# Biases of six groups moved two by two, and tables of scales stored 128 times

### Which function is being tuned?

```python
x = x + _L0_xattn_ref(_layernorm(x), ctx_4096, mask, position_bias, ln_weight, w_q, w_k, w_v, w_out)
x = x + _L0_ffn_ref(_layernorm(x), Wg, Wu, Wd, ag, au, ad)

def _L0_xattn_ref(...):
    x = _rmsnorm(hidden_states, ln_weight)
    h_q, h_k, h_v = x @ w_q.T, key_value @ w_k.T, key_value @ w_v.T   # 32 heads of 128
    score = jnp.einsum('bqhd,bkhd->bhqk', h_q, h_k) + position_bias[None]
    score = softmax(jnp.where(m, score, -jnp.inf)); score = jnp.where(m, score, 0.0)
    attn = jnp.einsum('bhqk,bkhd->bqhd', score, h_v).reshape(b, lq, H * DH)
    return hidden_states + attn @ w_out.T

def _L0_ffn_ref(...):
    gate = jnp.einsum('bsh,ih->bsi', x, Wg) * ag
    up = jnp.einsum('bsh,ih->bsi', x, Wu) * au
    return jnp.einsum('bsi,hi->bsh', silu(gate) * up, Wd) * ad
```

### What was edited?

The biases of groups 2 to 7 lie in memory as three pairs, each row of a pair twice as long (4 KB), and are loaded by three transfers of 512 KB into two adjoining buffers, behind k3, k5 and k7; those of groups 0 and 1 are loaded as before. A pair waits until both of its buffers are free, and both groups of a pair wait for its one semaphore. `ag` and `ad` are stored with 128 equal rows in memory and loaded row by row. The bytes moved are the same.

```diff
-BIAS_BEHIND = [("v", 1), ("v", 2), ("k", 3), ("k", 4), ("k", 5), ("k", 6), ("k", 7), ("v", 7)]
+BIAS_BEHIND = [("v", 1), ("v", 2), ("k", 3), ("k", 5), ("k", 7)]
...
-        bm = [sb(f"bias{i}", [P, HG, S]) for i in range(BIAS)]
+        bm_rows = [sb(f"bias_rows{i}", [P, 2 * HG * S]) for i in range(BIAS // 2)]
+        bm = [bm_rows[i // 2][:, i % 2 * HG * S:(i % 2 + 1) * HG * S].rearrange("p (h n) -> p h n", n=S) for i in range(BIAS)]
...
+        def bias_landed(g):
+
+            with_it = g if g < 2 else g - g % 2
+            return bias_in[with_it % BIAS], 16 * (with_it // BIAS + 1)
+
...
-            def load_bias(g):
+            def load_bias(n):
+                if n < 2:
+                    sp.dma_start(bm_rows[0][:, n * HG * S:(n + 1) * HG * S], bias_first[n]).then_inc(bias_in[n], 16)
+                    return
+                g = 2 * (n - 1)
                 if g >= BIAS:
-                    sp.wait_ge(masked, g - BIAS + 1)
-                sp.dma_start(flat(bm[g % BIAS]), bias[g]).then_inc(bias_in[g % BIAS], 16)
+                    sp.wait_ge(masked, g + 1 - BIAS + 1)
+                sp.dma_start(bm_rows[g % BIAS // 2][:, :], bias[n - 2]).then_inc(bias_in[g % BIAS], 16)
...
-                    sp.dma_start(ad_sb[:, :], ad.rearrange("(o n) -> o n", o=1).broadcast_to([P, D])).then_inc(ad_in, 16)
+                    sp.dma_start(ad_sb[:, :], ad).then_inc(ad_in, 16)
...
-                    sp.dma_start(ag_sb[:, :], ag.rearrange("(o n) -> o n", o=1).broadcast_to([P, FF]))\
-                        .then_inc(ag_in, 16)
+                    sp.dma_start(ag_sb[:, :], ag).then_inc(ag_in, 16)
...
-                pool.wait_ge(bias_in[g % BIAS], 16 * (g // BIAS + 1))
+                pool.wait_ge(*bias_landed(g))
...
-        "bias": a("L0_xattn_position_bias").reshape(G, HG, S, S).transpose(0, 2, 1, 3).reshape(G, S, HG * S),
+        "bias_first": bias[0:2],
+        "bias": bias[2:].reshape(G // 2 - 1, 2, S, HG * S).transpose(0, 2, 1, 3).reshape(G // 2 - 1, S, 2 * HG * S),
...
-        "ag": a("L0_ffn_ag"),
-        "ad": a("L0_ffn_ad"),
+        "ag": np.broadcast_to(a("L0_ffn_ag"), (P, FF)),
+        "ad": np.broadcast_to(a("L0_ffn_ad"), (P, D)),
```

More of the change, by code:

```diff
@@ L122, with program @@
            2, 1, 1, 3, 1]
-def program(nc, begin, begin_x, bias, pairs, wq, wk, wv, wo, wgu, wgu_last, wd, wd_last, wd_end, ag, ad, out):
+def program(nc, begin, begin_x, bias_first, bias, pairs, wq, wk, wv, wo, wgu, wgu_last, wd, wd_last, wd_end, ag, ad, out):
     f32 = mybir.dt.float32
@@ L536, in add_mask @@
             def add_mask(g):
-                dve.wait_ge(bias_in[g % BIAS], 16 * (g // BIAS + 1))
+                dve.wait_ge(*bias_landed(g))
                 if g == 0:
@@ L990 @@
     full = (len(FB) - 1) * D
+    bias = a("L0_xattn_position_bias").reshape(G, HG, S, S).transpose(0, 2, 1, 3).reshape(G, S, HG * S)
     first_k = a("L0_xattn_w_k")[0:PAIR * GW].reshape(PAIR, GW, DC, P).transpose(2, 3, 0, 1).reshape(DC, P, PAIR_WIDTH)
```

### What does the profiler show before the change?

How to read it: one execution, slowest core, us unless ns; L and a number is a source line. 1 busy time by engine, 2 the same in 40 slices (tenths; PEclk the granted TensorE clock), 3 DMA queues, 4 the chain that set the end, 5 groups by cost and what they waited for, 6 DMA issues and landing times.

```text
span 156.7 us, 2266 instructions; the slowest of 8 cores (154.9 to 156.7 us)
## 1 busy us (share of the span) xinstructions
PE 149.6 (95%) x809; PEld 126.2 (81%) x809; DVE 125.2 (80%) x154; ACT 118.7 (76%) x214; POOL 16.6 (11%) x24
## 2 busy tenths in 40 slices
PE   6799799999999999999999999999999999999993
PEld 6699379768988888888888888898888878888872
DVE  0103506997997999999989699989998988899994
ACT  3101116899899999998998999999988977868820
POOL 1005003000510050021300400004000003000000
PEclk9999999999999999999999999999999999999999
DMA  4999999999999999999999999999999999998101
GB/s 93 271 295 295 322 331 342 332 317 338 349 318 358 314 337 335 318 336 316 326 354 338 334 320 341 330 326 351 322 330 321 288 309 317 353 230 207 62 0 67
DMA packets 8041, 46.01 MB, mean 294 GB/s; under 512 B 896, under 2 KB 1152, under 8 KB 3424
## 3 DMA queue, kind: packets, MB, share of 16 engines
q1 hardware_dynamic: 8032, 45.89, 91.3%
HBM read 45.62 MB, written 0.26 MB: 293 GB/s over the span
## 4 chain that ended last, share of the span: by engine, by line
DMA 60%; DVE 22%; ACT 8%; issue 5%; SPq 3%; ACTq 0%; DVEq 0%
DMA raw<-in_wgu 16%; DMA raw<-in_wo 15%; DMA first<-in_wv 15%; DMA raw<-in_wq 14%; DVE w_lo L533 10%; ACT w_hi L378 4%; DVE w_lo L529 3%; ACT pr L414 2%; SPq L305 2%; SPq L296 1%; DVE bias L673 1%; DVE first L700 1%; DVE nrm L559 1%; ACT v L391 1%; DVE bias L664 1%
## 5 line engine op out<-in xcount | busy, mean ns | idle before, releaser
L533 DVE TENSOR_TENSOR w_lo<-raw,w_hi 128x1024 fp32r<-128x1024 f32 (+1 forms) x52 | 62.3, 1233 | 9.8 <-ACT w_hi L378 9.7
L378 ACT ACTIVATE w_hi<-raw 128x1024 fp32r<-128x1024 f32 (+1 forms) x52 | 51.8, 1033 | 7.3 <-DMA raw<-in_wv 2.4
L723 PE MATMUL bank<-w_hi,cT_hi 128*128 128x512 f32 x56 | 22.8, 408 | 0.0
L723 PE MATMUL bank<-w_hi,cT_lo 128*128 128x512 f32 x56 | 21.9, 391 | 0.0
L343 POOL TENSOR_TENSOR bias<-bias,maskadd 128x512 f32<-128x512 f32 x8 | 12.3, 1539 | 82.1 <-DMA bias<-in_bias 82.1
L533 DVE TENSOR_TENSOR w_lo<-first,w_hi 128x1024 fp32r<-128x1024 f32 x16 | 19.8, 1268 | 1.4 <-ACT w_hi L378 1.3
L723 PE MATMUL bank<-w_hi,xT_hi 128*128 128x512 f32 (+1 forms) x52 | 20.5, 395 | 0.0
L723 PE MATMUL bank<-w_hi,xT_lo 128*128 128x512 f32 (+1 forms) x52 | 19.3, 381 | 0.0
L378 ACT ACTIVATE w_hi<-first 128x1024 fp32r<-128x1024 f32 x16 | 16.4, 1056 | 1.8 <-DMA first<-in_wk 0.7
L723 PE MATMUL bank<-w_lo,cT_hi 128*128 128x512 f32 x56 | 15.2, 390 | 0.0
L723 PE MATMUL bank<-w_hi,at_hi 128*128 128x512 f32 x36 | 14.6, 405 | 0.0
(11 more groups left out here) (96 smaller groups left out, 233.2 us busy)
## 6 DMA issues: line engine op xcount, KB each, us to landing
raw<-in_wq SPq DMA_DIRECT2D x7, 1024.0 KB, 24.1
raw<-in_wo SPq DMA_DIRECT2D x7, 1024.0 KB, 22.9
raw<-in_wv SPq DMA_DIRECT2D x6, 1024.0 KB, 22.0
raw<-in_wk SPq DMA_DIRECT2D x4, 1024.0 KB, 23.3
bias<-in_bias SPq DMA_DIRECT2D x8, 256.0 KB, 23.2
first<-in_wv SPq DMA_DIRECT2D x2, 1024.0 KB, 22.2
first<-in_wk SPq DMA_DIRECT2D x2, 1024.0 KB, 23.6
first<-in_wgu SPq DMA_DIRECT2D x2, 1024.0 KB, 22.3
```

Of the source, the lines that this page charges most:

```text
L378: act.activation(part_of(w_hi, item, piece), part_of(raw, item, piece), ACT.Copy, scale=scale)\
L533: dve.tensor_tensor(part_of(w_lo, item, piece), part_of(raw, item, piece), part_of(w_hi, item, piece), ALU.subtract).then_inc(lo_ready, 1)
L723: return pe.matmul(dst, stationary[part][0:rows, c, :], chunk_of(ring, item, c, cols), start=first, stop=last)
```

### How long did it take before?

| what | value |
|---|---|
| time, median of 3 runs | 158.46 us (158.21 to 158.92) |
| time of the profiled execution | 158.53 us |
| its span, slowest core | 156.7 us (cores from 154.9) |
| PE, DVE, ACT, POOL busy | 149.6, 125.2, 118.7, 16.6 us |
| DMA | 46.01 MB, mean 294 GB/s |
| packets | 8041; under 512 B 896, under 2 KB 1152, under 8 KB 3424 |
| chain that ended last | DMA 60%, DVE 22%, ACT 8% |
| from issue to landing: a bias, `ag`, `ad` | 23.2, 24.4, 22.8 us |

### Did it help?

Run time stayed within half a per cent, up by 0.49%.

In 20 runs of each kernel the changed one took 159.30 us at the median, the one before 158.79 us. The ratio is 1.0049, 95% interval 1.0028 to 1.0071: slower by about half a per cent. These two medians are of all 20 runs; the runs in which the cores of one die were held at a lower granted clock (some 177 us) are left out of every ratio and of every time further down.

A forecast was written before the change was run, and what follows sets the result against it. It took TensorE and the DMA engines as both nearly full, so a DMA gain alone is worth little. 158.46 - 0.2 (tables) + 0.1 (moved biases) = 158.36, about 158.3 us, between 157.3 and 159.3.

The forecast's parts named there:

- The bound: From 110 to 118 us DMA share is 0.99 and TensorE busy 7.97 of 8 us; a DMA gain alone earns little.
- the 0.1 us for what the change moves: At k3, bias bytes delay the q and k weights behind them by 0.79 us; a stall of 0.1 us at worst.
- The rival: Early bias eats the margin of q3, o2 or q7; TensorE stalls 0.79 us once, giving 159.2 us; slower had 0.24.
- the later weights: Weights behind k3 land 0.79 us later; of 3.1 us before TensorE's use the first split takes about 1, so it fits.
- the wait of the last pair for the fourth masked group: From 63.42 us the queue stands still for 3.6 us; some 22 us of work lie in it, so it doesn't run dry.
- The tables: Near the gate's table, reads without repeated rows return at most 1.07 us of DMA time; 0.2 us taken as gain.
- The longer bias rows: Bias transfers of twice the size were given nothing that counts, as stretches with small bias rows run as fast.

### Why was the prediction wrong?

**Main cause.** The changed kernel is slower because GpSimd adds the mask to the biases of groups 2 and 3 one right after the other, as soon as the pair has landed, and both adds lie under the two splits of k3 (the k weights of group 3) and the normalisation that VectorE makes from about 42 us on. VectorE then takes 3.4 to 4.6 us for the splits in place of 2.4 to 3.2, and where they take only 3.4, 1.58 us in place of 0.75 for the normalisation. TensorE gets the probabilities of group 1 about 0.84 us later: from its first product of the values of group 0 to its first turn of these probabilities it takes 8.10 us for 7.26, means of eight cores. TensorE is nearly full from there to the end, so that comes out at the end: the ratio is 1.0049. With the second add alone held back, the transfers as changed, the kernel took 157.36 us against 158.37 of the changed and 157.46 of the one before on the same chip. With two adds put under the splits in the kernel before, no transfer moved, it took 158.35 us. Of these 0.9 us some 0.6 are in that stretch (7.86 us for 7.26); where the rest lies was not followed.

What puts the adds so late is in part open. With the two biases sent one behind the other, each with its own semaphore, the stretch was 7.36 us (mean of the six cores at full clock); with the first add also made to wait for both landings it was 8.03. So in the trace it is the joint landing. In the times it is not separated from the place in the queue: without the wait two runs took 158.18 and 158.59 us, with it the median is 158.64, and the kernel before took 157.26.

**The bound was read rightly.** I said that TensorE and the DMA are both nearly full and that a stall of TensorE is never won back. In the changed kernel the chain that ended last is TensorE for 67% of the span, from 49.24 us to nearly the end.

**The step that failed: the 0.1 us for what the change moves.** I forecast a little faster (158.3 us), and it became slower. For the moved biases I followed the transfers (bytes, order, when a buffer comes free) and not the work that a landing sets off. GpSimd was 11% busy and stood in no term of the sum. But its adds start when a bias lands, they are not free to VectorE, and a joint landing both delays the first add by the second's bytes and puts the second right behind it. In place of 0.1 us the move cost 0.84. The trace of the kernel before had the sign of it, core 7:

```profile
24.79 1.27 POOL L343 TENSOR_TENSOR bias<-bias,maskadd 128x512 f32<-128x512 f32 x1 [9.37 <-DMA bias<-in_bias]
...
55.97 1.96 POOL L343 TENSOR_TENSOR bias<-bias,maskadd 128x512 f32<-128x512 f32 x1 [12.27 <-DMA bias<-in_bias]
...
56.90 1.58 DVE L559 SCALAR_TENSOR_TENSOR pr<-pr,some,rinv 128x512 f32<-128x512 f32 x1
```

One add took 1.27 us and another 1.96, and the normalisation that met the second took 1.58 us, where one alone takes 0.75. I passed over it.

**The rival had the number and not the cause.** "The early bias eats the margin of q3, TensorE stalls 0.79 us" gave 159.2 us, and 159.30 was measured. The bias does eat some of the margin: ScalarE waited 0.27 to 1.00 us for q3 on four of eight cores, where before one core did. But TensorE waited for VectorE alone, and with the bias bytes where the change puts them and only the second add held, ScalarE still waited on three cores and the stretch was 7.25 us on every core. That the two times agree is chance: 0.79 us was the time of 256 KB at 334 GB/s, and 0.84 us is what VectorE lost beyond its slack.

**The slack was there, for the transfers.** I allowed 0.1 us for the later weights and judged the wait of the last pair for the fourth masked group harmless. The runs show no cost of either: the queue stood still from 63.4 to 66.8 us, and the way from the probabilities of group 1 to the second turn of x is 81.14 us for 80.97. The 0.17 us more are not the transfers': with two adds put under the splits and no transfer moved it is 81.10 us, and with the transfers moved and the second add held 80.86.

**The tables: faster to load, and worth nothing.** I put 0.2 us down for them, and this term missed too. The table of the gate landed 21.0 us after its issue for 24.4, `ad` 18.1 for 22.8, and the rate from 118 to 124 us rose from 292 to 318 GB/s, all on core 7. In the changed kernel the way from the second turn of x to the end is 0.17 us shorter (27.68 us for 27.85), but that is not the tables: with two adds under the splits and the tables of one row it is 27.68 us as well, and on one chip it was 27.62 us with the tables alone changed and 27.65 and 27.66 in two kernels that kept them. The time says the same: with two adds under the splits and the one-row tables it was 158.35 us, in the changed kernel beside it 158.37. With the tables alone changed the ratio is 1.0016 (0.9976 to 1.0056).

**The longer bias rows** brought no rate: from 60 to 80 us core 7 moved 329 GB/s before and after.

**The chance was set too low.** I gave slower 0.24. TensorE was full, and VectorE's slack in that stretch was about a microsecond: one more add behind the first cost it some 1.1 us, and that mostly passed unseen; two adds right under the splits cost it 1.76 us (4.12 for 2.36), and that did not. I now think that in such a kernel a shift in the order of work is more likely to cost than to gain.

### What carries over to other kernels?

Ask of every transfer that is merged or moved what its landing starts, on which engine, and what runs beside it then. An engine that is 11% busy can slow the one next to it: here two adds that lie apart fit into slack, while the same two back to back under two splits of VectorE cost 0.84 us. If transfers must be joined, hold the second piece of work back with a wait on something later; here two lines gave the time back. And where the tensor engine is full, look for no gain from a faster DMA: 318 GB/s for 292 around the table of the gate earned nothing that the runs show.

### What did the runs show of the hardware that was not expected?

**VectorE and GpSimd take turns.** A split of k3 (two inputs in SBUF) takes 1.22 us alone, an add of GpSimd on 128x512 with both inputs in SBUF 1.30. With two adds under two splits, from 40.78 to 45.40 us, all four took 4.62 us; one after another they would be 2 x 1.30 + 2.36 = 4.96. So hardly anything overlapped. VectorE's add of a PSUM bank and a bias is different: on core 0 of the kernel before it took 0.68 us at 41.73, and GpSimd's add of 41.97 to 43.27, which lay over it, took 1.30, both as they do alone. The Trainium skill, "SBUF — State Buffer", section "Who interferes with whom", says that a VectorE instruction with two SBUF inputs contends with a GpSimd instruction that reads SBUF, and one with at most one SBUF input, outside the two-port modes, does not; the trace agrees in both halves (4.12 us for 2.36, and 0.68 us unchanged). The Trainium skill, "SBUF — State Buffer", section "SBUF: two separate sides", calls the shared pair "an exclusive lock, not a bandwidth split"; the 4.62 us are near that.

**A row read 128 times is slower than 128 rows.** The bytes are the same, and near the table of the gate the rate was 292 GB/s with one row read for all partitions and 318 with the rows laid out, on core 7. On one chip, over all eight cores, it was 316 to 358 GB/s with the tables alone changed, and 270 to 299 in the two kernels that kept the one-row tables (one more add, and the moved bias); on another it was 330 to 345 in the changed kernel with the second add held, and 259 to 290 in the one with two adds under the splits. Why the one row is slower, no run shows.
